# The first layer norm of each batch on GpSimd instead of VectorE

**Trace summary.** The page is one execution under the profiler, slowest core; times in us unless marked ns, Lnnn a source line. Parts: engine busy times, 40 slices in busy tenths (PEclk is TensorE's granted clock), DMA queues, the critical chain, the costliest instruction groups (busy, mean ns, idle before and its releaser), DMA issues.

```text
span 2779.5 us, 68166 instructions
## 1 busy us (share of the span) xinstructions
PE 2714.8 (98%) x22036; PEld 2328.9 (84%) x22036; DVE 1872.0 (67%) x6920; ACT 1539.6 (55%) x3850; POOL 1238.7 (45%) x1435
## 2 busy tenths in 40 slices
PE   8999999999999999999999999999999999999998
PEld 6777777777777777888888888888888888888887
DVE  8999999999999998676444445555555555555553
ACT  6888888888888888433333333333333333333332
POOL 3444444444444444000000026666666666666664
PEclk9999999999999999999999999999999999999999
DMA  3222222222222222423322234444444444444433
GB/s 114 79 79 79 79 77 77 81 79 80 79 77 78 81 79 85 142 91 104 102 91 91 91 99 82 82 84 83 82 84 84 84 84 83 83 84 83 84 61 42
DMA packets 222833, 235.12 MB, mean 85 GB/s; under 512 B 22000, under 2 KB 201584, under 8 KB 222576
## 3 DMA queue, kind: packets, MB, share of 16 engines
q1 hardware_dynamic: 172720, 165.61, 18.9%
q0 software_dynamic: 49152, 67.14, 14.7%
q10 hardware_dynamic: 832, 0.53, 0.1%
HBM read 130.44 MB, written 102.76 MB: 84 GB/s over the span
## 4 chain that ended last, share of the span: by engine, by line
PE 80%; DVE 13%; issue 6%; DVEq 0%; POOL 0%; ACT 0%; DMA 0%; ACTq 0%; POOLq 0%
PE bank L1036 38%; PE high L1057 20%; PE high L395 7%; DVE sc L673 4%; PE bank L371 4%; PE low L414 3%; DVE qk L660 3%; PE low L336 2%; PE low L1021 2%; PE low L330 1%; PE high L405 1%; DVE att L687 1%; DVE xn L647 1%; DVE st L634 1%; DVE nmax L673 1%
## 5 line engine op out<-in xcount | busy, mean ns | idle before, releaser
L548 ACT ACTIVATE pr<-sc,nmax 128x128 f32<-128x128 f32 x2048 | 651.5, 396 | 0.0
L1036 PE MATMUL bank<-xhi,whi 128*128 128x512 f32 x1536 | 605.3, 394 | 0.6 <-issue 0.5
L1036 PE MATMUL bank<-xhi,wlo 128*128 128x512 f32 x1536 | 598.3, 390 | 0.0
L1036 PE MATMUL bank<-xlo,whi 128*128 128x512 f32 x1536 | 597.9, 389 | 0.0
L980 POOL DMA_INDIRECT out<-yo,idx x256 | 423.1, 1653 | 304.7 <-DVE yo L1335 200.9
L673 DVE CUSTOM_DVE_ANT_0 sc<-bank,nbias 128x128 f32<-128x128 f32 x2048 | 460.4, 285 | 23.8 <-issue 17.7
L1146 ACT ACTIVATE nbias<-bank 128x512 f32<-128x512 f32 x384 | 229.0, 596 | 441.1 <-PE bank L1036 440.9
L960 POOL DMA_INDIRECT inp<-normed_rows,idx x256 | 279.7, 1092 | 428.4 <-DVE xlo L1296 315.0
L1317 DVE TENSOR_TENSOR hlo<-nbias,hhi 128x512 fp32r<-128x512 f32 x384 | 265.9, 693 | 270.2 <-ACT hhi L1152 270.2
L1152 ACT ACTIVATE hhi<-nbias 128x512 fp32r<-128x512 f32 x384 | 242.9, 632 | 360.6 <-DVE nbias L1310 360.5
L1057 PE MATMUL high<-whi,hlo 128*128 128x256 f32 x1520 | 430.1, 283 | 0.0
(11 more groups left out here) (105 smaller groups left out, 4097.3 us busy)
## 6 DMA issues: line engine op xcount, KB each, us to landing
xt<-in_x SPq DMA_DIRECT2D x128, 128.0 KB, 2.1
ct<-in_ctx SPq DMA_DIRECT2D x128, 128.0 KB, 2.1
x_rows<-x SPq DMA_DIRECT2D x128, 128.0 KB, 1.7
normed_rows<-x SPq DMA_DIRECT2D x128, 128.0 KB, 1.7
normed_rows_transposed<-x2T SPq DMA_DIRECT2D x128, 128.0 KB, 1.7
inp<-normed_rows_transposed SPq DMA_DIRECT2D x32, 512.0 KB, 5.2
res<-x_rows SPq DMA_DIRECT2D x32, 512.0 KB, 4.7
out<-yo SPq DMA_DIRECT2D x32, 512.0 KB, 3.3
```

Source lines behind the costliest of these rows:

```text
L548: act.activation(pr[s % 2][:, g, j, :], sc[s % 2][:, g, j, :], ACT.Exp, bias=nmax[s % 2][:, g, j:j + 1], scale=-1.0).then_inc(exp_done[g], 1)
L1036: last = pe.matmul(bank[:, :], w[k][ws][:, c * F + f * P:c * F + (f + 1) * P], x[s][:, c, :], start=m == 0, stop=m == len(parts) - 1)
```

**Old kernel.**

| | before |
|---|---|
| median of 3 runs | 2780.99 us |
| the profiled execution | 2781.27 us, span 2779.5 us |
| PE (TensorE matmul) busy | 2714.8 us, 98% |
| DVE busy | 1872.0 us, 67% |
| ACT busy | 1539.6 us, 55% |
| POOL (GpSimd) busy | 1238.7 us, 45% |
| chain that ended last | PE 80%, DVE 13%, issue 6% |
| granted TensorE clock, mean | 0.998 |

**Task.**

```python
h = layernorm(x)                      # the first norm: (x - mean) / sqrt(var + 1e-5)
q, k, v = h @ Wq + bq, ctx @ Wk + bk, ctx @ Wv + bv
x = x + softmax(q k^T / 4 + bias) v   # 16 heads of 16 features
n = layernorm(x)                      # the second norm
x = x + experts(n) + shared_expert(n) # top 16 tokens of each batch and expert
```

**Patch.** The first norm (`norm_in`) moves from DVE's body to GpSimd's, where it comes first, ahead of the residual. GpSimd's `keep_residual` moves ahead of its `inverse_root` of batch b + 4. DVE's statistics of a batch now wait for the norm that read the same `mv1` buffer two batches earlier, since another engine does it.

```diff
--- before.py
+++ after.py
@@ -287,6 +287,14 @@
                 wait(pool, x1_done, b - 3)
                 pool.tensor_tensor(xb[s % 4][:, :], xt[s % 4][:, :], bv_all[:, :], ALU.add).then_inc(xb_done, 1)
 
+            def norm_in(b, s):
+                ready, used = count(pool, b + 1), count(pool, b - 1)
+                pool.wait_ge(par0, 4)
+                pool.wait_ge(rstd1, ready)
+                wait(pool, t_done, used)
+                pool.tensor_scalar(xn[s % 2][:, :], xt[s % 4][:, :], mv1[s % 2][:, 0:1], rs1[s % 2][:, 0:1],
+                                   ALU.subtract, ALU.mult).then_inc(xn_done, 1)
+
             def residual(b, s):
                 pool.wait_ge(att_done, b + 1)
                 if at_least(b, 2):
@@ -303,12 +311,14 @@
                                    ALU.subtract, ALU.mult).then_inc(x2_done, 1)
 
             def body(b, s):
+                if live(b + 3):
+                    norm_in(b + 3, s + 3)
                 if live(b - 1):
                     residual(b - 1, s - 1)
+                if live(b + 3):
+                    keep_residual(b + 3, s + 3)
                 if live(b + 4):
                     inverse_root(b + 4, s + 4, stats1, mv1, rs1, eps1, rstd1)
-                if live(b + 3):
-                    keep_residual(b + 3, s + 3)
                 if live(b - 1):
                     inverse_root(b - 1, s - 1, stats2, mv2, rs2, eps2, rstd2)
                     second_norm(b - 1, s - 1)
@@ -639,13 +649,8 @@
 
             def stats_in(b, s):
                 dve.wait_ge(x_ld[s % 4], 16 * rounds(b, s, 4))
+                wait(dve, xn_done, b - 1)
                 stats(xt[s % 4], b, s, st1, mv1, var1, stats1)
-
-            def norm_in(b, s):
-                dve.wait_ge(rstd1, b + 1)
-                wait(dve, t_done, b - 1)
-                dve.tensor_scalar(xn[s % 2][:, :], xt[s % 4][:, :], mv1[s % 2][:, 0:1], rs1[s % 2][:, 0:1],
-                                  ALU.subtract, ALU.mult).then_inc(xn_done, 1)
 
             def queries_and_keys(b, s):
                 dve.wait_ge(qk_done, b + 1)
@@ -732,8 +737,6 @@
                     probs_out(b, s, 1)
                 if live(b + 1):
                     add_bias_and_max(b + 1, s + 1, 2)
-                if live(b + 3):
-                    norm_in(b + 3, s + 3)
                 if isinstance(b, int) and b == -3:
                     constants()
                 if live(b + 2):
```

**Outcome.** About level: a run takes 0.25% less time than it did.

With the norm on GpSimd the kernel takes 2774.48 us (median of 20 runs, 2772.83 to 2776.9); the kernel before, in its 20 runs, takes 2781.62 us. The ratio is 0.9975, 95% interval 0.9968 to 0.9982: 7.1 us less, 0.25%.

The account below looks back on a forecast made before the run. The prediction took the attention loop joining DVE and TensorE, both nearly full, as the bound. Its terms, -1 - 2.2 + 0.8, gave about -2.4 us, so 2778.5 us, range 2765 to 2784.

Parts of the forecast that it names:

- DVE's freed time is spent waiting for the projections: Attention, at `qk`: DVE and TensorE arrive together, so without `xn` DVE waits for the projection and the loop keeps its length.
- an ordinary batch: Usual pass of the attention loop: 0.01 us less for each, about 1 us in 128 batches.
- the turn of the hardware loop: Batch after each turn: projection ends 503.95, `qk` starts 504.07; 0.08 us can come back, 2.2 us over 28 turns.
- GpSimd has the room: GpSimd in attention: waits 3.4 us per batch for `att`, the norm takes 1.23 us, so the residual isn't pushed back.
- The slower way: GpSimd's norm slows DVE's `sc` and `qk` by some 0.07 us per batch, 9 us, 2790 us; slower by over 0.2%: 0.15.
- the fill: Start of the kernel: the first norm of all becomes 1.23 - 0.41 = 0.8 us longer.
- within 0.2%: Whole kernel: time stays within 0.2% of the kernel before, chance 0.53.

**Why the prediction was right where it counted, and where its sum was wrong.**

**The main cause: DVE's freed time is spent waiting for the projections.** The prediction said that `qk` (DVE's making of queries and keys) needs both DVE and the end of TensorE's projections, that the two arrive together, and that without the norm `xn` DVE would wait. That is what happened. In the hardware loop an ordinary batch takes 8.40 us before and after (the prediction allowed 0.01 us for each, 1 us in all, which didn't come); `xn` (0.41 us, 0.35 us of DVE's issue) is gone from DVE, and DVE stands idle 0.16 to 0.26 us ahead of `qk` for the projections; `qk` starts 0.04 us behind their end, in an ordinary batch as before. With half of the key projection left out on both kernels, the old one stays at 8.38 us per ordinary batch and the new one goes to 8.06: moving the norm is then worth 34.2 us instead of 7.1. So the projections hold the gain, and neither TensorE's total work nor GpSimd does.

**Right: the turn of the hardware loop.** In the batch after a turn the projections end a little ahead of DVE, so there some of the norm comes back. Predicted 0.08 us for each of 28 turns, 2.2 us; measured 0.074 us (8.478 to 8.404 us), 28 of which are 2.1 us. With the order of GpSimd's steps changed alone nothing of it comes.

**Right: GpSimd has the room.** Its wait for `att` (DVE's normalised output) fell from 3.4 to 2.5 us per batch, and TensorE nowhere waited for the moved norm. The slower way that the prediction feared, by which the norm on GpSimd slows DVE's `sc` and `qk` by 0.07 us a batch, had no row behind its price and didn't come: `sc` took 285 ns (286 before) and `qk` 484 (482).

**Wrong: the fill.** The sum had +0.8 us, because the first norm is slower on GpSimd (1.23 us for 0.41). The first `att` came 1.41 us earlier. Two things were missed. The first norm wasn't what TensorE waited for: its transposes (`low<-ident,xn`) stand behind the key projection of the first batch. And in the kernel before, DVE had the norm of the second batch in its list ahead of the first `qk`. The timeline of the fill, before:

```profile
5.57 0.41 DVE L647 TENSOR_SCALAR xn<-xt,mv,rs 128x256 f32<-128x256 f32 x1 [0.78 <-POOL rs L281]
5.96 1.19 PE L336 MATMUL low<-ct,wk_s 128*128 128x128 f32 x8
6.99 0.38 PE L330 MATMUL low<-ident,xn 128*128 128x128 f32 x2
...
7.91 1.16 PE L336 MATMUL low<-xT,wq_s 128*128 128x128 f32 x8 [0.54 <-ACT xT L521]
...
9.66 0.72 POOL L288 TENSOR_TENSOR xb<-xt,bv_all 128x256 f32<-128x256 f32 x1
9.73 0.80 DVE L647 TENSOR_SCALAR xn<-xt,mv,rs 128x256 f32<-128x256 f32 x1 [0.95 <-POOL rs L281]
...
10.45 0.47 DVE L656 SCALAR_TENSOR_TENSOR qk<-low,scale,bq_neg 128x256 f32<-128x256 f32 x1
```

And after:

```profile
5.60 1.23 POOL L295 TENSOR_SCALAR xn<-xt,mv,rs 128x256 f32<-128x256 f32 x1 [0.20 <-POOL rs L281]
5.71 1.13 PE L346 MATMUL low<-ct,wk_s 128*128 128x128 f32 x8
6.88 0.44 PE L340 MATMUL low<-ident,xn 128*128 128x128 f32 x2
...
7.86 1.16 PE L346 MATMUL low<-xT,wq_s 128*128 128x128 f32 x8 [0.54 <-ACT xT L531]
...
9.17 0.48 DVE L661 SCALAR_TENSOR_TENSOR qk<-low,scale,bq_neg 128x256 f32<-128x256 f32 x1 [0.57 <-PE low L346]
```

The first norm ends at 5.98 before and 6.83 after, but the transposes start at 6.99 and 6.88: the 0.8 us fell into time in which TensorE was at the key projection. The queries' projection then ends at 9.07 and 9.02, so nearly alike, but before the change `qk` comes at 10.45, behind the second norm (for which DVE had first waited 0.95 us), and after it at 9.17. The 1.28 us is the queue in front of `qk`, which the prediction didn't look at: it priced the moved operation and not what stood behind it. TensorE's clock doesn't make the difference between these two executions: in both, the projections of the second batch ran mostly at the lower clock, and took 3.31 us before and 3.57 after. How much of the 1.41 us is lasting stays open: the first `att` came at 32.78 to 33.87 us in three kernels with the norm on DVE and at 30.40 to 32.55 in three with it on GpSimd, so single fills scatter by as much.

**Missing: three batches in which DVE does bind.** In batches 3, 4 and 5 DVE also splits a weight matrix into a high and a low half, and there it is late: in the kernel before, TensorE stands idle 0.85 us for DVE's copy of the transposed probabilities (`pT`) and again 0.85 us for `qk`:

```profile
57.58 0.63 PE L426 MATMUL high<-ident,oT 128*128 128x128 f32 x4 [0.85 <-DVE pT L680]
...
59.92 0.41 PE L361 MATMUL low<-ident,x 128*128 128x128 f32 x2 [0.85 <-DVE qk L660]
```

There nearly all of the norm comes through: 0.32 us per batch with the norm moved alone. The other 0.35 us per batch come from the order of GpSimd's steps: the cast that makes the high half took 1.01 us while GpSimd added the kept residual beside it, and takes 0.66 us now that the addition comes earlier. With that order changed alone the batches go from 10.14 to 9.79 us. Together 2.03 us, and the prediction had none of it: it priced an ordinary pass, the turn of the loop and the fill, and not these three.

On what holds the cast the Trainium skill says, under "SBUF — State Buffer", section "SBUF: two separate sides", that VectorE and GpSimd share a pair of ports under an exclusive lock: of a GpSimd operation and a VectorE operation that runs in a two-port mode, or has two SBUF inputs while GpSimd's reads SBUF, the one that starts first keeps the pair for the whole instruction. The trace agrees that the addition holds the cast up (kernel before):

```profile
52.60 0.73 POOL L288 TENSOR_TENSOR xb<-xt,bv_all 128x256 f32<-128x256 f32 x1
...
52.87 1.01 DVE L713 CAST whi<-w_raw 128x1024 fp32r<-128x1024 f32 x1
```

The addition ended at 53.33 and the cast 0.55 us later, where the cast alone takes 0.66. That the lock lasts for the whole instruction isn't settled by it: in the fill, the second norm on DVE ended 0.15 us after such an addition (10.53 and 10.38), and alone it takes 0.41.

So the sum of -2.4 us had one term right (2.2 for the turns), one that didn't come (1 for the ordinary batches), one with the wrong sign (+0.8 for -1.41) and one left out (2.03). Attention ended 5.7 us earlier, and the profiled span is 6.6 us shorter, of which 0.9 us is scatter behind attention. By the medians the change gives 7.1 us, three times the forecast, and 0.25% (0.18 to 0.32%) is not the outcome that the prediction held likeliest, within 0.2%. The time fell in the stated range because what was wrong was small against what was right: that 0.35 us off DVE in each of 128 batches, 45 us, would come to almost nothing.

**What to carry to other kernels.**

Where two engines meet at one operation, look at both arrivals before pricing what is taken from one: here they were some 0.02 us apart at most (with half of the key projection left out and the norm still on DVE, an ordinary batch fell from 8.40 to 8.38 us), and 0.35 us less on one side was worth nothing until the other side was shortened too. Look for the passes that aren't ordinary (the fill, the turn of a loop, extra work put into a few passes) and price each by itself: nearly all of this gain lay there. And price a moved operation by what stood behind it in the queue that it left, not only by its length in the new one.

**What was not expected of the hardware.**

- GpSimd's work is stretched too, not only DVE's. Its power -1/2 on 128 values takes 0.56 us, and 1.01 us with the cast beside it (kernel after, the first of the three batches):

```profile
51.15 1.01 POOL L281 TENSOR_TENSOR rs<-rs,ppow 128x1 f32<-128x1 f32 x1
51.47 0.66 DVE L718 CAST whi<-w_raw 128x1024 fp32r<-128x1024 f32 x1
```

  The blocked time stands in the record as a longer instruction, not as a wait. And the order of the records doesn't tell who is held: GpSimd's began 0.32 us ahead of the cast, yet it was the one stretched, to 0.03 us behind the cast's end, while the cast kept its 0.66 us.
- The norm with two per-row scalars takes GpSimd 1.22 us, longer than its addition of two full tiles of the same shape, 0.73 us; DVE does the norm in 0.41.
- The fill scatters with TensorE's clock. Busy time and granted clock (the number before the last two) of the 16 projections of the second batch, in the kernel after (two stretches), and with the norm moved alone:

```profile
12.48:14.00 1.52, 1.52 (x7) 1.52 (x8) 1.52 (x17) 1.09 (x2) 1.35 (x3) 0.50 0.55 160
14.00:15.40 1.40, 1.40 (x8) 1.40 (x8) 0.45 (x6) 0.00 (x0) 0.63 (x1) 0.50 0.00 0
```

```profile
12.76:14.82 2.06, 2.06 (x17) 2.06 (x18) 1.48 (x15) 1.10 (x2) 1.74 (x2) 1.00 0.33 93
```

  Almost wholly at 0.50, the lower level of 1.2 GHz, they took 3.57 us (the last of them ran beyond these rows), and at 1.00 (2.4 GHz) 2.07. Of the six kernels' traces only the one with the norm moved alone has no such dip. In both shown here TensorE had stood idle for 1.47 us before its scores, so what decides between the two isn't shown. One such dip of 1.5 us is as large as a whole term of this prediction.
